# Ten of sixteen edge tiles per head kept in DRAM for the decoder, with four staging slots taken partly from the edge ring

**Profiler page.** One profiled execution on the slowest core, in us unless ns is written; L12 is line 12 of the kernel. 1 busy time (PEld: TensorE's weight loads), 2 busy tenths in 40 slices (PEclk: granted clock), 3 DMA queues, 4 the chain that ended last, 5 costly groups with the idle time before them and its releaser, 6 DMA issues. The chain is left out here.

```text
span 1510.4 us, 23738 instructions
## 1 busy us (share of the span) xinstructions
PE 1233.4 (82%) x7901; PEld 975.6 (65%) x7901; DVE 1104.8 (73%) x1857; ACT 931.0 (62%) x1143; POOL 463.0 (31%) x502
## 2 busy tenths in 40 slices
PE   5999997469999994459999995489965389999991
PEld 5899997369999994324343442323324379999991
DVE  6557778559889885616759897456787679989984
ACT  4556554146666663279999972599931056666662
POOL 1030000034455442202321522245330045455444
PEclk9999998569999997679999997689985589999996
DMA  8500001247777773203333330168721357777755
GB/s 310 220 1 1 2 1 45 88 142 246 244 235 249 245 231 126 75 28 140 139 140 139 139 161 6 56 224 287 278 100 56 119 160 252 249 229 250 250 162 177
DMA packets 114600, 234.21 MB, mean 155 GB/s; under 512 B 15192, under 2 KB 86256, under 8 KB 104048
## 3 DMA queue, kind: packets, MB, share of 16 engines
q1 hardware_dynamic: 104816, 208.51, 40.6%
q0 software_dynamic: 8832, 24.13, 4.8%
q10 hardware_dynamic: 896, 0.86, 0.2%
HBM read 179.40 MB, written 54.07 MB: 155 GB/s over the span
## 5 line engine op out<-in xcount | busy, mean ns | idle before, releaser
L1070 ACT ACTIVATE hid_x<-ps_hx,b_sb 128x256 f32<-128x256 f32 x368 | 154.2, 472 | 176.7 <-PE ps_hx L932 176.7
L930 PE MATMUL ps_hx<-rows_hi_x,w_hi_x 128*128 128x256 f32 x736 | 205.7, 279 | 2.8 <-DVE rows_lo_x L1095 2.8
L1445 POOL COPY near<-xn 128x64 f32<-128x64 f32 (+1 forms) x128 | 118.4, 935 | 291.5 <-PE ps_att_enc L1475 171.9
L930 PE MATMUL ps_yx<-w_hi_x,hid_hi_x 128*128 128x256 f32 x736 | 207.5, 282 | 0.0
L932 PE MATMUL ps_hx<-rows_hi_x,w_lo_x 128*128 128x256 f32 x736 | 205.3, 279 | 0.0
L931 PE MATMUL ps_hx<-rows_lo_x,w_hi_x 128*128 128x256 f32 x736 | 205.2, 279 | 0.0
L931 PE MATMUL ps_yx<-w_lo_x,hid_hi_x 128*128 128x256 f32 x736 | 203.8, 277 | 0.0
L932 PE MATMUL ps_yx<-w_hi_x,hid_lo_x 128*128 128x256 f32 x736 | 203.6, 277 | 0.0
L1545 DVE TENSOR_TENSOR edge<-edge,adjT 128x2048 f32<-128x2048 f32 x64 | 147.4, 2322 | 56.7 <-ACT edge L1413 56.6
L1407 ACT ACTIVATE edge<-f,f_half 128x2048 f32 x96 | 185.9, 1987 | 0.0
L1413 ACT ACTIVATE edge<-edge 128x4096 f32<-128x4096 f32 x48 | 172.5, 3601 | 0.0
(11 more groups left out here) (290 smaller groups left out, 2806.4 us busy)
## 6 DMA issues: line engine op xcount, KB each, us to landing
kept_dram<-x SPq DMA_DIRECT2D x32, 1024.0 KB, 3.9
x<-kept_dram SPq DMA_DIRECT2D x32, 1024.0 KB, 4.9
xn<-in_L_ffn_w SPq DMA_DIRECT2D x23, 1024.0 KB, 5.8
xnT<-in_L_ffn_w SPq DMA_DIRECT2D x23, 1024.0 KB, 7.1
xn<-in_L_ffn_W SPq DMA_DIRECT2D x23, 1024.0 KB, 5.5
xnT<-in_L_ffn_W SPq DMA_DIRECT2D x23, 1024.0 KB, 7.2
adj_rows<-in_adj SPq DMA_DIRECT2D x16, 1024.0 KB, 5.4
got_c<-results SPq DMA_DIRECT2D x16, 512.0 KB, 7.9
```

The source lines that it names most:

```text
L930: nc.tensor.matmul(out, w_hi, x_hi, start=start, stop=False)
L1070: nc.scalar.activation(hid[:, m, :], ps_h[:, m, :], ACT.Relu, bias=b1_sb[:, u, m:m + 1]).then_inc(hid_full, 1)
L1445: nc.gpsimd.tensor_copy(g.near[:, j % g.NEAR, 0:DH], k.xn[:, j, ds((hp * 2 + q) * DH, DH)]).then_inc(near_ready, 1)
```

**Old kernel.**

| what | before |
|---|---|
| median of 3 runs | 1514.29 us (1512.07 to 1514.64) |
| profiled execution, its own time / its span | 1512.46 us / 1510.4 us |
| TensorE, busy share of the span | 82% |
| VectorE / ScalarE | 73% / 62% |
| encoder attention, TensorE's first and last matmul start | 674.2 / 911.4 us |
| decoder attention, TensorE's first and last matmul start | 978.3 / 1103.9 us |
| TensorE in the decoder, idle until a load from `kept_dram` had landed | 21.4 us in 14 waits |
| TensorE in the decoder, idle until VectorE had masked a tile | 22.2 us in 14 waits |
| TensorE in the encoder, idle until GpSimd had filled `near` | 15.4 us in 8 waits |
| load of a kept tile, median from issue to landing | 4.9 us |

**Computes.**

```python
Xw = einsum('hnd,hde->hne', Xh, W)                  # 4 heads of 64 features
sig = sigmoid(f1[:, :, None] + f2[:, None, :])      # 4 x 2048 x 2048
att = softmax of sig over the neighbours (mask = adj)   # both patterns are adj here
Xa  = einsum('hij,hjd->hid', att, Xw)               # "encoder" attention
emb = mlp_block(batchnorm(Xa))
Y   = einsum('hij,hjd->hid', att, emb)              # "decoder": the same att again
Y   = einsum('hnd,hed->hne', Y, W)
out = mlp_block(elu(Y))
```

**Modification.** Ten of sixteen tiles of each head are kept (all but 2, 5, 7, 10, 12 and 15), so the decoder computes 24 tiles instead of 32 and loads 40 instead of 32. The staging slots are four instead of two: the two in `x` and two taken from the edge buffer, whose ring for computed tiles shrinks from 8 slots to 6. The hardware loops over pairs of heads are written out on all engines, so slot and semaphore numbers are constants.

```diff
--- before.py
+++ after.py
@@ -1359,8 +1359,6 @@
     M = len(KEPT)
     computed = [j for j in range(NT) if first or j not in KEPT]
     C = len(computed)
-    steps = [(q, j) for q in range(2) for j in range(NT)]
-
     def nth(q, j):
 
         return q * C + computed.index(j)
@@ -1368,6 +1366,9 @@
     def nth_kept(q, j):
 
         return q * M + KEPT.index(j)
+
+    SLOTS = g.SLOTS
+    heads = [(h, j) for h in range(H) for j in range(NT)]
 
     with ExitStack() as ctx, nc.Block() as block:
         ps = ctx.enter_context(nc.psum_tensor("ps_att_" + name, [P, 2, N], F32))
@@ -1380,45 +1381,46 @@
         last_ready, last_kept = k.sem("last_ready_" + name), k.sem("last_kept_" + name)
         HT = N // 2
         last_inv = g.edge[:, 0, 0:HT]
-        kept_moved = [k.sem(f"kept_moved{u}_{name}") for u in range(2)]
+        kept_moved = [k.sem(f"kept_moved{u}_{name}") for u in range(SLOTS)]
 
         @block.sync
         def _(sp):
-            with sp.Fori(0, H // 2) as hp:
-                for q in range(2):
-                    for j in KEPT:
-                        m = nth_kept(q, j)
-                        if first:
-                            sp.wait_ge(edge_ready, hp * (2 * NT) + (q * NT + j + 1))
-                            sp.dma_start(k.kept_dram[ds(hp * (2 * M) + m, 1)].rearrange("o p t -> p (o t)"), g.kept[:, m % 2, :]).then_inc(kept_moved[m % 2], 16)
-                        else:
-                            sp.wait_ge(kept_free, hp * (2 * M) + (m + 1))
-                            sp.dma_start(g.kept[:, m % 2, :], k.kept_dram[ds(hp * (2 * M) + m, 1)].rearrange("o p t -> p (o t)")).then_inc(kept_moved[m % 2], 16)
-            for u in range(2):
-                sp.wait_ge(kept_moved[u], 16 * H * M // 2)
+            for h in range(H):
+                for j in KEPT:
+                    m = nth_kept(h, j)
+                    u = m % SLOTS
+                    there = k.kept_dram[m:m + 1].rearrange("o p t -> p (o t)")
+                    if first:
+                        sp.wait_ge(edge_ready, h * NT + j + 1)
+                        sp.dma_start(there, g.kept[u]).then_inc(kept_moved[u], 16)
+                    else:
+                        sp.wait_ge(kept_free, m + 1)
+                        sp.dma_start(g.kept[u], there).then_inc(kept_moved[u], 16)
+            for u in range(SLOTS):
+                sp.wait_ge(kept_moved[u], 16 * H * M // SLOTS)
 
         @block.scalar
         def _(act):
-            with act.Fori(0, H // 2) as hp:
-                def tanh_of(q, j):
-                    c = nth(q, j)
-                    act.wait_ge(g.f1_sb, 4 * H)
-                    act.wait_ge(edge_free, hp * (2 * C) + (c + 1))
-                    nc.scalar.activation(g.edge[:, c % g.RING, :], g.f1[:, ds(hp * 2 + q, 1), :].rearrange("p o t -> p (o t)"), ACT.Tanh,
-                                         scale=0.5, bias=g.f2_half[:, j, ds(hp * 2 + q, 1)]).then_inc(tanh_ready, 1)
-
-                def exp_of(c):
-                    act.wait_ge(tanh_ready, hp * (2 * C) + (c + 2))
-                    two = g.edge[:, c % g.RING:c % g.RING + 2, :]
-                    nc.scalar.activation(two, two, ACT.Exp, scale=0.5).then_inc(exp_ready, 1)
-
-                mine = [(q, j) for q in range(2) for j in computed]
-                tanh_of(*mine[0])
-                tanh_of(*mine[1])
-                for c in range(0, 2 * C, 2):
-                    for q, j in mine[c + 2:c + 4]:
-                        tanh_of(q, j)
-                    exp_of(c)
+            def tanh_of(h, j):
+                c = nth(h, j)
+                if c >= g.RING:
+                    act.wait_ge(edge_free, c + 1)
+                nc.scalar.activation(g.edge[:, c % g.RING, :], g.f1[:, h, :], ACT.Tanh, scale=0.5,
+                                     bias=g.f2_half[:, j, h:h + 1]).then_inc(tanh_ready, 1)
+
+            def exp_of(c):
+                act.wait_ge(tanh_ready, c + 2)
+                two = g.edge[:, c % g.RING:c % g.RING + 2, :]
+                nc.scalar.activation(two, two, ACT.Exp, scale=0.5).then_inc(exp_ready, 1)
+
+            mine = [(h, j) for h in range(H) for j in computed]
+            act.wait_ge(g.f1_sb, 4 * H)
+            tanh_of(*mine[0])
+            tanh_of(*mine[1])
+            for c in range(0, H * C, 2):
+                for h, j in mine[c + 2:c + 4]:
+                    tanh_of(h, j)
+                exp_of(c)
             if first:
                 act.wait_ge(last_ready, 2)
                 for side in range(2):
@@ -1433,52 +1435,44 @@
                 pool.wait_ge(sum_free, 2 + heads)
                 nc.gpsimd.tensor_tensor(k.xnT[rows, hp, :], k.xnT[rows, hp, :], g.inv[rows, hp, :], ALU.mult).then_inc(divided, 1)
 
-            def pair_of_heads(hp):
-                for i, (q, j) in enumerate(steps):
-                    qq, jj = steps[i - g.NEAR]
-                    wrap = 1 if i < g.NEAR else 0
-
+            for i, (h, j) in enumerate(heads):
+                if i >= g.NEAR:
+                    hh, jj = heads[i - g.NEAR]
                     if jj in computed:
-                        pool.wait_ge(edge_free, hp * (2 * C) + (nth(qq, jj) - wrap * 2 * C + 1 + g.RING))
+                        pool.wait_ge(edge_free, nth(hh, jj) + 1 + g.RING)
                     else:
-                        pool.wait_ge(kept_free, hp * (2 * M) + (nth_kept(qq, jj) - wrap * 2 * M + 1 + 2))
-                    nc.gpsimd.tensor_copy(g.near[:, j % g.NEAR, 0:DH], k.xn[:, j, ds((hp * 2 + q) * DH, DH)]).then_inc(near_ready, 1)
-                    if first and hp == 1 and (q, j) == (1, g.NEAR):
-                        divide(slice(0, P), 0, 2)
-
+                        pool.wait_ge(kept_free, nth_kept(hh, jj) + 1 + SLOTS)
+                nc.gpsimd.tensor_copy(g.near[:, j % g.NEAR, 0:DH], k.xn[:, j, h * DH:(h + 1) * DH]).then_inc(near_ready, 1)
+                if first and (h, j) == (3, g.NEAR):
+                    divide(slice(0, P), 0, 2)
             if first:
-                for hp in range(H // 2):
-                    pair_of_heads(hp)
                 divide(slice(0, DH), 1, 3)
-            else:
-                with pool.Fori(0, H // 2) as hp:
-                    pair_of_heads(hp)
 
         @block.tensor
         def _(pe):
             pe.sem_inc(edge_free, g.RING)
-            pe.sem_inc(kept_free, 2)
-            with pe.Fori(0, H // 2) as hp:
-                for q, j in steps:
-                    if j == 0:
-                        pe.wait_ge(sum_free, hp * 2 + (q + 1))
-                    pe.wait_ge(near_ready, hp * (2 * NT) + (q * NT + j + 1))
-                    if j in computed:
-                        pe.wait_ge(edge_ready, hp * (2 * C) + (nth(q, j) + 1))
+            pe.sem_inc(kept_free, SLOTS)
+            for h, j in heads:
+                q = h % 2
+                if j == 0 and h >= 2:
+                    pe.wait_ge(sum_free, h + 1)
+                pe.wait_ge(near_ready, h * NT + j + 1)
+                if j in computed:
+                    pe.wait_ge(edge_ready, nth(h, j) + 1)
+                else:
+                    m = nth_kept(h, j)
+                    pe.wait_ge(kept_moved[m % SLOTS], 16 * (m // SLOTS + 1))
+                edge = g.kept[nth_kept(h, j) % SLOTS] if j in KEPT else g.edge[:, nth(h, j) % g.RING, :]
+                for i in range(4):
+                    chunk = slice(i * 512, (i + 1) * 512)
+                    if first:
+                        ins = nc.tensor.matmul(ps[:, q, chunk], g.near[:, j % g.NEAR, :], edge[:, chunk],
+                                               start=(j == 0), stop=(j == NT - 1))
                     else:
-                        m = nth_kept(q, j)
-                        pe.wait_ge(kept_moved[m % 2], hp * (16 * M) + 16 * (m // 2 + 1))
-                    edge = g.kept[:, nth_kept(q, j) % 2, :] if j in KEPT else g.edge[:, nth(q, j) % g.RING, :]
-                    for i in range(4):
-                        chunk = slice(i * 512, (i + 1) * 512)
-                        if first:
-                            ins = nc.tensor.matmul(ps[:, q, chunk], g.near[:, j % g.NEAR, :], edge[:, chunk],
-                                                   start=(j == 0), stop=(j == NT - 1))
-                        else:
-                            half = slice(i % 2 * DH, i % 2 * DH + DH)
-                            ins = nc.tensor.matmul(ps[half, q, chunk], g.near[:, j % g.NEAR, 0:DH], edge[:, chunk],
-                                                   start=(j == 0), stop=(j == NT - 1))
-                    ins.then_inc(edge_free if j in computed else kept_free, 1)
+                        half = slice(i % 2 * DH, i % 2 * DH + DH)
+                        ins = nc.tensor.matmul(ps[half, q, chunk], g.near[:, j % g.NEAR, 0:DH], edge[:, chunk],
+                                               start=(j == 0), stop=(j == NT - 1))
+                ins.then_inc(edge_free if j in computed else kept_free, 1)
 
         @block.vector
```

(18 more changed lines are left out.)

**Predicted.** The prediction took ScalarE to pace the encoder, with TensorE close behind, and loads to bind the decoder after the change. It summed 1514.3 + 6 (encoder) - 4 (decoder) to about 1516 us, range 1506 to 1525.

**After the run.** Run time stayed within half a per cent, up by 0.42%.

The changed kernel took 1519.56 us (median of 6 runs, 1516.54 to 1520.34), the kernel before 1512.57 us beside it (6 runs, 1510.36 to 1514.64). The ratio is 1.0042 with a 95% interval of 1.0029 to 1.0055: slower by about 6.4 us. The profiled execution took 1516.54 us, with a span of 1514.8 us.

A forecast was written before the change was run, and what follows sets the result against it.

The forecast's parts named there:

- +6 us in the encoder: Encoder attention: stalls from the smaller ring were estimated to add 6 us, within 0 to +12 us.
- -4 us in the decoder: Decoder attention: from 126 us to about 122 us; -12 if loads keep up with TensorE, 0 if they don't gain.
- the smaller ring still turns in the steady state: Encoder: a slot returns in 9.3 us, before ScalarE needs it after 9.57 us; only about 8 us of slack goes.
- what the ring of eight absorbed now stops ScalarE, by 1 to 3 us a head: Encoder: PSUM copies at head changes, reciprocals and late GpSimd now stop ScalarE 1 to 3 us a head, estimated +6 us.
- GpSimd is sometimes late: Encoder: GpSimd's occasional lateness was counted among the hold-ups that stop ScalarE by 1 to 3 us a head.
- loads bind it, 3.03 us each: Decoder: 40 loads at 3.03 us each take 121 us, above TensorE's 113 us, so loads set the stage's time.
- The ceiling of 346 GB/s: Decoder: DMA engines 84% busy at 291 GB/s were taken to move about 346 GB/s when full.
- 12 us if the loads kept up: Decoder: the gain would be 12 us if loads kept up with TensorE, instead of the expected 4 us.
- The demand of 2.75 us a load: Decoder, strongest way to the other side: four outstanding loads reach TensorE's demand of 2.75 us each; about 1506 us overall.
- The written-out loops give nearly nothing: Loops over head pairs: writing them out gains nearly nothing, since no engine on the path waited at their ends.

**Why the prediction was right on the balance and wrong on its terms.**

The main cause is the encoder's ring. Cutting it from eight slots to six costs 14.8 us: with the loops written out and nothing else changed the kernel took 0.9985 of the time before, with the ring of six added 1.0083. The other two parts give back less: the written-out loops 2.3 us, and ten kept tiles with four slots in the decoder 5.6 us (with these and a ring of eight in the encoder the kernel took 0.9948 of the time before). 14.8 - 2.3 - 5.6 = +6.9 us by the parts, the two differences each known to about 3 us; the whole change measured +6.4 us (ratio 1.0042). The forecast was 1516 us within 1506 to 1525, with slower as the likeliest side, from +6 us in the encoder and -4 us in the decoder. The sign of the balance held, and the time lay in the range, in part by luck: against a forecast of +2 us the encoder was 8.8 us worse, and the loops (2.3 us) and the decoder (1.6 us) were better.

**Encoder, "the smaller ring still turns in the steady state": wrong, and this is the step that failed.** The prediction set 9.57 us that ScalarE takes until it needs the slot again against 9.3 us for the mask and two tiles on TensorE. Both were off, in opposite directions. ScalarE's records overlap by 0.09 us; by their starts two tanh take 3.79, an exp 3.51 and a tanh 1.90 us, and from the end of the pair's exp that leaves 9.1 us. The way back, measured from the end of an exp (701.31) to the start of the tanh that waited (710.92), is 9.61 us, since mask, TensorE and ScalarE each add a handshake. A reserve of 0.3 us was in truth a lack of 0.5 us, and it shows as a stop of 0.43 us on every fourth tile: 15.12 us for four tiles instead of 14.58 us. Summed over ScalarE's 20 stops in the changed kernel (14.8 us), those of 0.2 to 0.4 us in steady stretches make about 4.4 us, the slow start of TensorE 1.8 us, the two head changes and reciprocals 3.7 us, and the mask that GpSimd's multiply held up, with the head change behind it, 4.9 us. So the steady state, set at nothing, costs 4.4 us, and it leaves no reserve for the rest, which makes 10.4 us where 6 were thought likeliest. The whole term was given as 0 to 12 us; by the runs it is 14.8 us.

**Encoder, "what the ring of eight absorbed now stops ScalarE, by 1 to 3 us a head": right, but not that GpSimd is sometimes late.** With eight slots TensorE idled 2.35 us behind a mask that GpSimd's multiply held up, and ScalarE did not stop once in the encoder. With six slots TensorE idled 3.64 us there and ScalarE 3.50 us. The waits that the profile puts down to GpSimd's features (15.4 us in the encoder before) are no waits for them: in both kernels each tile's features were ready at least 4.3 us before its matmul, and what came last was VectorE's mask.

**Why it is the ring's coupling and not stores or GpSimd.** The slot of tile c-6 was needed before the exp of the pair ahead of it in ScalarE's order, because the tanh ran a whole pair ahead. With the same six slots, the same 40 stores and the same passes, but the tanh of tiles c+3 and c+4 put after each exp instead of c+2 and c+3 before it, ScalarE's waits in the encoder fell from 14.8 to 1.2 us and the stage from 250.4 to 235.7 us. With eight slots and the 40 stores it was 235.8 us. With six slots and only 32 stores it was 252.6 us. Stores have no measurable part in it. Whether the later tanh would also gain something with a ring of eight, no run shows.

**Decoder, "loads bind it, 3.03 us each": wrong in the mechanism, close in the size.** The ceiling of 346 GB/s was drawn by dividing 291 GB/s by the busy share of 84%. But the loads did not set the rate: ScalarE did, busy 59.97 of 60 us, with an exp of two tiles every 7.29 us. Its 32 tiles take 117 us, and one load for each of them, every 3.65 us, is 288 GB/s. TensorE did wait for loads there (21.4 us in 14 waits, weight loads and matmuls counted together), but no such wait ever stopped ScalarE. With ten kept tiles and four loads outstanding the engines moved 373 GB/s for 83 us, which is about what TensorE asks for at its pace of 1.72 us a tile, and TensorE never ran dry in that stretch. (The demand of 2.75 us a load that the prediction names follows from 1.72 us; its own 1.76 us a tile gives 2.82 us.) The Trainium skill, HBM Reference, "Specifications (TRN2)", says that a core streaming alone measures well above its share of 358 GB/s, about 425 GB/s. The 373 GB/s over 83 us lie above that share, and 428 GB/s in a window of 10 us at the decoder's start in one experiment lie at the second figure. The prediction gave 12 us if the loads kept up; they did, and the gain was 5.6 us. In the traces the change replaces ScalarE's pace, 1.82 us for each of 64 tiles, by TensorE's, 1.72 us: from the fifth tile on the kernel before took 6.9 us more than TensorE's own pace, the changed kernel 2.0 us, 1.66 us of it in one wait for GpSimd. The first four tiles cost both about the same (16.1 and 15.6 us): after the change the first two come from DRAM, then TensorE waits 3.02 us for the first computed one, and the granted clock is still 0.71 in the second 10 us. How much of the gain comes from the four slots and how much from the ten tiles, no run separates.

**"The written-out loops give nearly nothing": roughly right.** They give 2.3 us (0.1 to 4.4 by the interval; the profiled executions took about the same time, 1512.62 and 1512.46 us). In the encoder 1.4 us of it is seen, of which 1.28 us is the table reload at ScalarE's loop turn: the records just around it had no idle time, but the reload itself is time that ScalarE doesn't compute, and it was overlooked. Where the rest comes from is not shown.

**What to carry to other kernels.**

Before slots are taken from a ring, write down the whole loop that returns a slot, by the starts of records and with the handshakes (here 15.12 us for two pairs), and compare it with the pace of the engine that sets it (14.58 us); a reserve of a few tenths is none, and every hold-up that the deeper ring hid comes on top. How many slots a producer needs depends as much on the order of its passes as on the ring: with six slots, one tile less of lead gave the encoder as much as the two slots did (235.7 against 235.8 us), and it shortened the decoder's start as well. Before a transfer rate is stretched by its busy share, ask which engine paced it: the 291 GB/s were ScalarE's pace, not the loads' limit. Where two stages share a buffer, let each have its own division: eight and two in the encoder, six and four in the decoder kept both gains.

**What the runs showed of the hardware.**

- With two loads outstanding the DMA engines moved a mean of 282 GB/s (1008 to 1068 us of the kernel before), with four 381 GB/s (1015 to 1075 us after), although each load then took 7.4 us to land instead of 4.9 us. Neither is a limit of the loads: 288 and 381 GB/s are what ScalarE's and TensorE's pace asked for. Dividing by the mean busy share of 82% would have given 344 GB/s as the most, too little.
- A VectorE mask that met GpSimd's multiply of 128x2048 f32 ended 2.15 us after the multiply did, in both kernels and in all four experiments, whether it had begun 2.16 or 3.25 us before that end; undisturbed it takes 2.29 us. It looks as if the mask worked only once the multiply was over; no run tests that by itself.
- A stage's first ten microseconds are worth a look. With a wait of 1.04 instead of 3.02 us for the first computed tile, 32 matmul records at the same place took 7.09 us instead of 10.08 us, because the full clock was back earlier. The wait alone doesn't explain it: with 2.97 us another run had one slow tile where this one had two.
- A wait that the profile puts down to GpSimd can be VectorE's: a semaphore that rises last need not be the one that the waiting tile needs. In the encoder all 17 tile starts so labelled followed their own mask by 0.15 us, while their own features had been ready for at least 7.5 us. In the decoder one such wait (1.66 us, at 1096.07) is GpSimd's in truth: the copy for that very tile ended 0.05 us before.
